# The expert stage reordered: shared expert first, routing weights turned later, second normalised rows by ScalarE

## The chip, the cores and the metric

One core of one Trainium2 chip runs the whole program. Its engines are TensorE (PE), VectorE (DVE), ScalarE (ACT), GpSimd (POOL) and the queue of SyncE (SP), which here issues every DMA. The metric is the device time of one execution in microseconds (us).

## What is computed

The program chains a gated state-space block, a mixture of experts, an attention block and a ternary layer; all in fp32. Rows are 8192 (32 sequences of 256 steps) with 128 features. The change touches the first stage, which computes per row x:

```python
n  = (x - mean(x)) / sqrt(var(x) + 1e-5)           # rows for router and experts
n2 = n * rsqrt(var(n) + 1e-6)                      # second rows, for the state-space block
scores = sigmoid(n @ router.T)                     # 16 experts in 4 groups
group_scores = sum of the best 2 scores of each group; keep the best 2 groups
tidx = best 4 experts of those; tw = scores[tidx] / sum * 2.5
routed = sum_e tw[e] * (silu(n @ gate[e].T) * (n @ up[e].T)) @ down[e].T
shared = (silu(n @ sh_gate.T) * (n @ sh_up.T)) @ sh_down.T
g = silu(routed + shared)
```

and, for the scan that follows, a causal convolution of four taps over n2 @ W_in, the step widths dt, the drives dt * xc, and the diagonals of B and C.

## The kernel before

`expert_phase` cuts the rows into 16 chunks of 512. The 16 experts of width 64 are taken two at a time, so a chunk has NJ = 9 slots of 128 hidden columns: 8 expert pairs and, as slot 8, the shared expert. A slot j is a chain over the engines: PE makes the gate and the up product (`gate_up`, L471 and L472), ScalarE the silu of the gate (`main`, L636), DVE the product of both (`multiplied`, L782), POOL multiplies it with the routing weights spread over the partitions, `cb` (`weighted`, L414; not for the shared expert), and PE adds the down product into `py` (`down`, L483). The buffers `gu`, `sl`, `hb` and `hid` are double, so `gate_up` of slot j waits for the DVE product of slot j - 2, and PE runs `down` of slot j - 2 behind it.

Between the slots the other work of three chunks is woven in by hand, one fixed order per engine. The body for k does the experts of chunk k, the routing and the convolution of chunk k + 1, and the norms of chunk k + 2. There is no planner: each engine runs its own list, with semaphores between them, and a waiting instruction holds all behind it. Bodies run from k = -2 to 15; the first two have no experts, the last two no norms, the last no routing.

What stands where, before the change:
- Norms (`norms_of`, DVE L803 and L805, slot 5): `xn` and `xr` (the second rows), four operations each, after POOL's `roots`, a chain of seven small operations (slot 1). PE turns `xr` (`turn_xr`, L538) behind down 4, ScalarE copies it out (`xrT`, L736) behind silu 7, and PE projects it (`project`, L495) behind down 5. `turn_xn` (L543) ends the body.
- Routing (`routing`, DVE, 35 counted links, slots 1 to 4; each waits for the one before): the weights `c` of chunk k + 1. PE turns them (`turn_c`, L532) in front of gate product 6, ScalarE copies them (`cT`, L727), SP stores 32 KB, waits, and loads them back spread out, in four DMAs of 512 KB (`cb`).
- Step widths: `width_rows`, an abs, a tanh and a log on ScalarE, `softplus` (DVE L828, slot 4 behind the routing), a second tanh, `clamped` and `drive_rows` (L833 and L839, slot 6), and `diagonals` (L821, slots 7 and 8).
- Convolution: ScalarE multiplies eight taps (`scaled`, L652), POOL adds them (`sum_taps`, L440, slots 0 to 5), ScalarE applies the silu (`convolved`, L663).
- PE's small products share two places in PSUM: `one` (turns and logits) and `pair` (projections, widths, turned `xc`), so each user waits until the one before has been copied out. `project` waits until `drive_rows` has read the turned `xc` out of `pair`.

The stage ends when all stores have landed; then the scan starts on all engines at once.

## Time and profile before

| | us |
|---|---|
| median of 3 runs | 1710.32 |
| lowest, highest | 1708.38, 1721.88 |
| the profiled execution | 1705.03 |
| its span | 1703.2 |
| PE busy | 1465.5 (86%) |
| DVE busy | 1393.5 (82%) |
| ACT busy | 1202.6 (71%) |
| POOL busy | 1101.4 (65%) |
| mean granted clock of PE | 0.915 |
| expert stage | 0 to about 687 |

Busy time is a sum over stages with different bounds, so it is read per stretch. In the views below, "idle before" is the time that an engine stood before the instruction, and the arrow names what ended it; PEld is PE's weight load, a name with q the engine's own queue.

### The profile page before, as it was taken

Reading aid. Unit: us, or ns where it says so; the run is one execution under the profiler, and the core shown is the slowest. Engines: PE = TensorE matmul, PEld = TensorE weight load, DVE = VectorE, ACT = ScalarE, POOL = GpSimd, SP = SyncE. Lnnn points to the kernel's source line nnn. Section 1 sums busy time; section 2 is a strip of 40 time slices with the busy share of each in tenths; the row PEclk is TensorE's granted clock in tenths of the full one; section 3 lists DMA queues with packets and bytes.
Section 4 is the critical chain, followed back from the end, with each engine's and each line's share of the span. In section 5 each row is a group of like instructions: output and inputs, shape, how many; then the busy total and the mean of one; then the engine's idle time right before and its main releaser. Section 6 shows DMA issues by size and latency. Waiting matters only on the chain. (4 is left out here: it accounts for less than half of the span.)

```text
span 1703.2 us, 32818 instructions
## 1 busy us (share of the span) xinstructions
PE 1465.5 (86%) x10216; PEld 904.0 (53%) x10216; DVE 1393.5 (82%) x2668; ACT 1202.6 (71%) x1990; POOL 1101.4 (65%) x756
## 2 busy tenths in 40 slices
PE   4988888888888889788988888889888885888888
PEld 2444444444444444455555555555555554777765
DVE  4787788888888886688899998999899974888866
ACT  3555555555555555687889897998888865888874
POOL 3555555555555555777898897988889855555510
PEclk9999999999999999677799897988799887999999
DMA  4455656555555657667556555656556623222103
GB/s 125 119 177 175 188 179 182 182 177 167 167 167 168 186 181 217 165 164 162 154 150 158 155 152 138 158 156 155 139 155 157 153 70 89 75 74 76 47 2 99
DMA packets 274822, 245.41 MB, mean 144 GB/s; under 512 B 22672, under 2 KB 244752, under 8 KB 274704
## 3 DMA queue, kind: packets, MB, share of 16 engines
q1 hardware_dynamic: 274704, 243.97, 51.5%
q8 instruction: 58, 0.95, 0.2%
q14 instruction: 60, 0.49, 0.1%
HBM read 159.48 MB, written 84.41 MB: 143 GB/s over the span
## 5 line engine op out<-in xcount | busy, mean ns | idle before, releaser
L1099 POOL TENSOR_TENSOR s_z<-e_a,s_dtb 128x1024 f32<-128x1024 f32 x168 | 392.3, 2369 | 2.5 <-DMA s_dtb<-dt 2.5
L414 POOL TENSOR_TENSOR m_hid<-m_hb,m_cb 128x512 f32<-128x512 f32 x128 | 201.6, 1575 | 278.7 <-DVE m_hb L782 278.6
L1267 DVE TENSOR_TENSOR s_a<-s_h,s_dA 128x512 f32<-128x512 f32 x512 | 328.1, 684 | 12.0 <-ACT s_dA L1204 12.0
L1204 ACT ACTIVATE s_dA<-s_z 128x512 f32<-128x512 f32 x512 | 288.4, 596 | 54.2 <-DVE s_a L1267 51.8
L1282 DVE TENSOR_TENSOR s_h<-s_a,s_U 128x512 f32<-128x512 f32 x460 | 294.9, 684 | 5.8 <-PE s_U L1125 5.8
L1196 ACT ACTIVATE s_z<-s_z 128x1024 f32<-128x1024 f32 x256 | 266.8, 1042 | 8.1 <-POOL s_z L1099 8.0
L636 ACT ACTIVATE m_sl<-m_gu 128x512 f32<-128x512 f32 x144 | 85.7, 595 | 223.3 <-PE m_gu L472 223.1
L1125 PE MATMUL s_U<-s_dtx,s_bd 32*128 32x256 f32 x1344 | 207.9, 432 | 30.6 <-DVE s_h L1282 26.3
L1099 POOL TENSOR_TENSOR s_z<-e_a,e_dtb 128x1024 f32<-128x1024 f32 x88 | 206.3, 2372 | 0.0
L1125 PEld LDWEIGHTS s_U<-s_dtx,s_bd 32*128 32x128 f32 x1344 | 128.6, 202 | 84.9 <-DVE s_h L1282 30.1
L471 PE MATMUL m_gu<-m_xnT,m_gate_w 128*128 128x512 f32 x288 | 161.7, 645 | 0.8 <-DVE m_hb L782 0.8
L782 DVE TENSOR_TENSOR m_hb<-m_sl,m_gu 128x512 f32<-128x512 f32 x128 | 87.8, 686 | 79.1 <-ACT m_sl L636 74.7
L472 PE MATMUL m_gu<-m_xnT,m_up_w 128*128 128x512 f32 x288 | 152.4, 611 | 0.0
L483 PE MATMUL m_py<-m_hid,m_down_w 128*128 128x512 f32 x288 | 147.3, 594 | 1.7 <-POOL m_hid L414 1.6
L1125 PE MATMUL s_U<-e_dtx,e_bd 32*128 32x256 f32 x704 | 119.4, 464 | 20.6 <-DVE s_h L1282 16.4
L1166 PE MATMUL s_Y<-s_h,s_cd 128*32 128x256 f32 x1344 | 105.7, 469 | 0.0
L1125 PEld LDWEIGHTS s_U<-e_dtx,e_bd 32*128 32x128 f32 x704 | 72.5, 217 | 52.8 <-DVE s_h L1282 21.4
L472 PEld LDWEIGHTS m_gu<-m_xnT,m_up_w 128*128 128x128 f32 x288 | 58.8, 204 | 77.1 <-issue 77.1
L483 PEld LDWEIGHTS m_py<-m_hid,m_down_w 128*128 128x128 f32 x288 | 55.1, 192 | 74.5 <-issue 67.5
L440 POOL TENSOR_TENSOR m_acc<-m_acc,m_tap 128x512 f32<-128x512 f32 x64 | 80.9, 1264 | 5.9 <-POOL m_rstd L433 5.4
L652 ACT ACTIVATE m_tap<-m_xi,m_taps 128x512 f32<-128x512 f32 x128 | 83.4, 716 | 0.0
L1166 PEld LDWEIGHTS s_Y<-s_h,s_cd 128*32 128x32 f32 x1344 | 46.3, 131 | 54.3 <-issue 33.8
(201 smaller groups left out, 2819.7 us busy)
## 6 DMA issues: line engine op xcount, KB each, us to landing
m_cb<-cs SPq DMA_DIRECT2D x64, 512.0 KB, 8.5
bcd<-m_bcd SPq DMA_DIRECT2D x32, 1024.0 KB, 12.1
s_dtb<-dt SPq DMA_DIRECT2D x168, 128.0 KB, 2.9
e_dtb<-dt SPq DMA_DIRECT2D x88, 128.0 KB, 2.9
s_dtx<-dtx SPq DMA_DIRECT2D x84, 128.0 KB, 3.0
s_bd<-bcd SPq DMA_DIRECT2D x84, 128.0 KB, 3.1
s_cd<-bcd SPq DMA_DIRECT2D x168, 64.0 KB, 2.8
G<-m_G SPq DMA_DIRECT2D x16, 512.0 KB, 2.9
```

What stands on the lines that cost most here:

```text
L414: pool.tensor_tensor(hid[:, s], hb[:, s], cb[:, p, j], ALU.mult).then_inc(hid_ok.sem, 1)
L471: pe.matmul(gu[:, s, 0], gate_w[:, j * P:(j + 1) * P], xnT[:, p], start=True, stop=True)
L472: pe.matmul(gu[:, s, 1], up_w[:, j * P:(j + 1) * P], xnT[:, p], start=True, stop=True).then_inc(gu_ok.sem, 1)
L483: pe.matmul(py[:], down_w[:, j], hid[:, s], start=(j == 0), stop=(j == NJ - 1)).then_inc(down_ok.sem, 1)
L782: v.tensor_tensor((hb if j < NJ - 1 else hid)[:, s], sl[:, s], gu[:, s, 1], ALU.mult).then_inc(hb_ok.sem, 1)
L1099: pool.tensor_tensor(z[:, t % ZR].rearrange("p (n d) -> p n d", n=4), a16[:], dtb[j % RING][:, t % 4].unsqueeze(1).broadcast_to([P, 4, DI] ...
L1125: mm = pe.matmul(U[:, t % 2, n // 2, n % 2 * DI:(n % 2 + 1) * DI], bd[s][r, q, n % 2 * P:(n % 2 + 1) * P], dtx[s][r, q], start=True, stop= ...
L1166: mm = pe.matmul(Y[q * B:(q + 1) * B, 0:DI], cd[s][:, q, n * B:(n + 1) * B], h[:, (4 * j + q) % HR, n * DI:(n + 1) * DI], start=False, sto ...
L1196: act.activation(z[:, t % ZR], z[:, t % ZR], ACT.Tanh, scale=-1.0 / 16).then_inc(th_ok.sem, 1)
L1204: act.activation(dA[:, at], z[:, t % ZR, at], ACT.Exp, scale=16.0).then_inc(dA_ok.sem, 1)
L1267: v.tensor_tensor(a[:, at], h[:, (t - 1) % HR, at], dA[:, at], ALU.mult).then_inc(v_ok.sem, 1)
L1282: v.tensor_tensor(h[:, t % HR, at], a[:, at], U[:, t % 2, half], ALU.add).then_inc(v_ok.sem, 1)
```

## The change

- The shared expert becomes slot 0, the expert pairs slots 1 to 8. POOL has nothing to multiply in slot 0 and does the roots and a tap sum there.
- The roots are five links; the last pow (`rms`) stands behind the signal that frees DVE. DVE computes `xn` alone, in slot 3; ScalarE computes `xr` as `xn` times `rms`, behind `gr`. The last two tap multiplications and the halo copy move from there to in front of silu 3.
- The best groups are found by comparing all pairs at once; the routing is 28 links, spread over slots 1, 2, 4, 5 and 6, the last four behind `drive_rows`. `softplus` goes in front of slot 4's links.
- PE turns `xr` between gate product 6 and down 4, and `c` behind `project`, in front of gate product 8. ScalarE copies in that order.
- SP stores `xn` first, then `G`, `g`, `dt`, `dtx`, `xc`, and then the weights, with the loads of `cb` behind them.

```diff
+                if has_norms(kk):
+                    wait(xn_ok, xn_ok.at(k2))
+                    sp.dma_start(rows_of("xn", k2), xn[:]).then_inc(xn_st.sem, 16)
                 if has_routing(kk):
                     wait(G_ok, G_ok.at(k1))
                     sp.dma_start(rows_of("G", k1), G[:]).then_inc(G_st.sem, 16)
                 if has_rows(kk):
                     store_rows(k - 1)
+                if has_experts(kk):
+                    wait(dt_ok, dt_ok.at(k))
+                    sp.dma_start(rows_of("dt", k), dt[:]).then_inc(dt_st.sem, 16)
+                    wait(dtx_ok, dtx_ok.at(k))
+                    sp.dma_start(rows_of("dtx", k), dtx[:]).then_inc(dtx_st.sem, 16)
+                if has_routing(kk):
+                    wait(xc_ok, xc_ok.at(k1, 2))
+                    sp.dma_start(scratch["xc"][:, bass.ds(k1 * MT, MT)].rearrange("(c p) t -> p c t", p=P),
+                                 xc[:, 1 - p]).then_inc(xc_st.sem, 16)
                 if has_routing(kk):
                     wait(cT_ok, cT_ok.at(k1))
                     sp.dma_start(scratch["cs"][bass.ds(k1 * E_ALL, E_ALL), :], cT[:]).then_inc(c_st.sem, 16)
-                if has_norms(kk):
-                    wait(xn_ok, xn_ok.at(k2))
-                    sp.dma_start(rows_of("xn", k2), xn[:]).then_inc(xn_st.sem, 16)
-                if has_routing(kk):
                     wait(c_st, c_st.at(k1))
                     if has_rows(kk):
         ...
                 if has_experts(kk):
-                    wait(dt_ok, dt_ok.at(k))
-                    sp.dma_start(rows_of("dt", k), dt[:]).then_inc(dt_st.sem, 16)
-                    wait(dtx_ok, dtx_ok.at(k))
-                    sp.dma_start(rows_of("dtx", k), dtx[:]).then_inc(dtx_st.sem, 16)
-                if has_routing(kk):
-                    wait(xc_ok, xc_ok.at(k1, 2))
-                    sp.dma_start(scratch["xc"][:, bass.ds(k1 * MT, MT)].rearrange("(c p) t -> p c t", p=P),
-                                 xc[:, 1 - p]).then_inc(xc_st.sem, 16)
-                if has_experts(kk):
                     store_diagonals(k, 0)
         ...
-                if j % 4 == 0:
-                    pool.wait_ge(cb_ld[j // 4].sems[p], cb_ld[j // 4].at(k, p, 2))
+                e = j - 1
+                if e % 4 == 0:
+                    pool.wait_ge(cb_ld[e // 4].sems[p], cb_ld[e // 4].at(k, p, 2))
                     pool.sem_inc(spare, 1)
                 ready(down_ok, down_ok.at(k, j - 1))
                 pool.wait_ge(hb_ok.sem, hb_ok.at(k, j + 1))
-                pool.tensor_tensor(hid[:, s], hb[:, s], cb[:, p, j], ALU.mult).then_inc(hid_ok.sem, 1)
+                pool.tensor_tensor(hid[:, s], hb[:, s], cb[:, p, e], ALU.mult).then_inc(hid_ok.sem, 1)
         ...
-                link(pool.tensor_tensor(rstd[:, 0], pt[:, 0], mhalf[:], ALU.pow))
-                link(pool.tensor_tensor(pt[:, 1], rstd[:, 0], rstd[:, 0], ALU.mult))
+                link(pool.tensor_tensor(rstd[:], pt[:, 0], mhalf[:], ALU.pow))
+                link(pool.tensor_tensor(pt[:, 1], rstd[:], rstd[:], ALU.mult))
                 link(pool.tensor_tensor(pt[:, 2], pt[:, 1], mv[:, :, 1], ALU.mult))
                 link(pool.tensor_scalar(pt[:, 3], pt[:, 2], 1e-6, None, ALU.add))
-                link(pool.tensor_tensor(pt[:, 1], pt[:, 3], mhalf[:], ALU.pow))
-                link(pool.tensor_tensor(rstd[:, 1], pt[:, 1], rstd[:, 0], ALU.mult))
                 pool.sem_inc(rstd_ok.sem, 1)
+                ready(xr_ok, xr_ok.at(k, 0))
+                pool.tensor_tensor(rms[:], pt[:, 3], mhalf[:], ALU.pow).then_inc(rms_ok.sem, 1)
         ...
-                for j in range(NJ - 1):
-                    if has_experts(kk):
+                for j in range(NJ):
+                    if has_experts(kk) and j >= 1:
                         weighted(k, p, j)
-                    if j == 1 and has_norms(kk):
+                    if j == 0 and has_norms(kk):
                         roots(k + 2)
                     if not has_routing(kk):
                         continue
                     if j == 0:
                         ready(xc_ok, xc_ok.at(k1, 0))
-                    for c, t in (((0, 1),), ((0, 2),), ((0, 3),), ((1, 1),), ((1, 2),), ((1, 3),), (), ())[j]:
+                    for c, t in (((0, 1),), ((0, 2),), ((0, 3),), ((1, 1),), ((1, 2),), ((1, 3),), (), (), ())[j]:
         ...
+            def w(j):
+                return (j - 1) % NJ
+
             def gate_up(k, p, j):
                 s = (p + j) % 2
                 pe.wait_ge(hb_ok.sem, hb_ok.at(k, j - 1))
-                pe.matmul(gu[:, s, 0], gate_w[:, j * P:(j + 1) * P], xnT[:, p], start=True, stop=True)
-                pe.matmul(gu[:, s, 1], up_w[:, j * P:(j + 1) * P], xnT[:, p], start=True,
+                pe.matmul(gu[:, s, 0], gate_w[:, w(j) * P:(w(j) + 1) * P], xnT[:, p], start=True, stop=True)
         ...
-                if j < NE:
-                    pe.wait_ge(hid_ok.sem, hid_ok.at(k, j + 1))
+                if j > 0:
+                    pe.wait_ge(hid_ok.sem, hid_ok.at(k, j))
                 else:
-                    pe.wait_ge(hb_ok.sem, hb_ok.at(k, NJ))
+                    pe.wait_ge(hb_ok.sem, hb_ok.at(k, 1))
                 if j == 0:
                     pe.wait_ge(g_ok.sem, g_ok.at(k, 0))
-                pe.matmul(py[:], down_w[:, j], hid[:, s], start=(j == 0), stop=(j == NJ - 1)).then_inc(down_ok.sem, 1)
         ...
             def turn_xr(k):
-                pe.wait_ge(xn_ok.sem, xn_ok.at(k))
+                pe.wait_ge(xr_ok.sem, xr_ok.at(k))
                 for q in range(MQ):
                     mm = pe.transpose(one[:, q * P:(q + 1) * P], xr[:, q], ident[:])
                 mm.then_inc(tp_r.sem, 1)
 
             def turn_xn(k):
+                pe.wait_ge(xn_ok.sem, xn_ok.at(k))
         ...
-                if has_routing(kk):
-                    pe.wait_ge(gr_ok.sem, gr_ok.at(k, 0))
-                    turn_c(k1)
                 if has_experts(kk):
                     gate_up(k, p, 6)
-                    down(k, p, 4)
                 if has_norms(kk):
                     if has_routing(kk):
-                        pe.wait_ge(cT_ok.sem, cT_ok.at(k1))
+                        pe.wait_ge(th_ok.sem, th_ok.at(k1))
+                    if has_rows(kk):
+                        pe.wait_ge(gr_ok.sem, gr_ok.at(k, 0))
                     turn_xr(k2)
                 if has_experts(kk):
+                    down(k, p, 4)
                     gate_up(k, p, 7)
                     down(k, p, 5)
                 if has_norms(kk):
@@ -608,10 +614,16 @@
                     if kk == -1:
                         pe.wait_ge(G_ok.sem, G_ok.at(0))
                     project(k2)
+                if has_routing(kk):
+                    if has_rows(kk):
+                        pe.wait_ge(gr_ok.sem, gr_ok.at(k, 0))
+                    turn_c(k1)
                 if has_experts(kk):
                     gate_up(k, p, 8)
                     down(k, p, 6)
                 if has_norms(kk):
+                    if has_routing(kk):
+                        pe.wait_ge(cT_ok.sem, cT_ok.at(k1))
                     turn_xn(k2)
         ...
+                if has_routing(kk):
+                    for t in range(2, 4):
+                        scaled(k1, 1, t)
+                    halo(k1)
+                if has_experts(kk):
                     main(k, p, 3)
                     act.wait_ge(a_sp.sem, a_sp.at(k, 2))
         ...
-                if has_routing(kk):
-                    for t in range(2, 4):
-                        scaled(k1, 1, t)
-                    halo(k1)
+                if has_norms(kk):
+                    act.wait_ge(xn_ok.sem, xn_ok.at(k2))
+                    act.wait_ge(rms_ok.sem, rms_ok.at(k2))
+                    act.wait_ge(tp_r.sem, tp_r.at(k2, 0))
+                    for q in range(MQ):
+                        ins = act.activation(xr[:, q], xn[:, q], ACT.Copy, scale=rms[:, q:q + 1])
+                    ins.then_inc(xr_ok.sem, 1)
                 if has_experts(kk):
                     main(k, p, 5)
                     act.wait_ge(sp_ok.sem, sp_ok.at(k))
                     act.activation(abf, zf, ACT.Tanh, bias=b_tanh[:, 0:1], scale=A_DT).then_inc(a_dt.sem, 1)
-                if has_routing(kk):
-                    act.wait_ge(c_tp.sem, c_tp.at(k1))
-                    act.wait_ge(c_st.sem, c_st.at(k1, 0))
-                    act.activation(cT[:], one[0:E_ALL], ACT.Copy).then_inc(cT_ok.sem, 1)
+                if has_norms(kk):
+                    act.wait_ge(tp_r.sem, tp_r.at(k2))
+                    act.activation(xrT[:], one[:], ACT.Copy).then_inc(xrT_ok.sem, 1)
                 if has_experts(kk):
                     main(k, p, 6)
                 if has_routing(kk):
                     convolved(k1, 1 - p, 0)
                 if has_experts(kk):
                     main(k, p, 7)
-                if has_norms(kk):
-                    act.wait_ge(tp_r.sem, tp_r.at(k2))
-                    act.activation(xrT[:], one[:], ACT.Copy).then_inc(xrT_ok.sem, 1)
                 if has_routing(kk):
                     convolved(k1, 1 - p, 1)
+                if has_routing(kk):
+                    act.wait_ge(c_tp.sem, c_tp.at(k1))
+                    act.wait_ge(c_st.sem, c_st.at(k1, 0))
+                    act.activation(cT[:], one[0:E_ALL], ACT.Copy).then_inc(cT_ok.sem, 1)
                 if has_experts(kk):
         ...
-                if j == NJ - 1:
+                if j == 0:
                     v.wait_ge(down_ok.sem, down_ok.at(k, j - 1))
-                elif j != 1:
-                    v.wait_ge(hid_ok.sem, hid_ok.at(k, max(j - 1, 0)))
-                v.tensor_tensor((hb if j < NJ - 1 else hid)[:, s], sl[:, s], gu[:, s, 1],
+                elif j != 2:
+                    v.wait_ge(hid_ok.sem, hid_ok.at(k, max(j - 2, 0)))
+                v.tensor_tensor((hb if j else hid)[:, s], sl[:, s], gu[:, s, 1],
                                 ALU.mult).then_inc(hb_ok.sem, 1)
         ...
+                v.wait_ge(xr_ok.sem, xr_ok.at(k, 0))
                 v.wait_ge(xn_st.sem, xn_st.at(k, 0))
                 for q in range(MQ):
-                    v.tensor_scalar(xn[:, q], x_in[:, p, q], mv[:, q, 0:1], rstd[:, 0, q:q + 1],
-                                    ALU.subtract, ALU.mult)
-                    ins = v.tensor_scalar(xr[:, q], x_in[:, p, q], mv[:, q, 0:1], rstd[:, 1, q:q + 1],
+                    ins = v.tensor_scalar(xn[:, q], x_in[:, p, q], mv[:, q, 0:1], rstd[:, q:q + 1],
         ...
-                wn = wins[:]
-                yield link(v.tensor_copy(wn, ahead[:].rearrange("p (q g) -> p q g", g=GROUPS)))
-                for s in (1, 2, 3):
-                    n = GROUPS - s
-                    yield link(v.tensor_tensor(cmp[:, :, 0:n], gs[:, :, 0:n], gs[:, :, s:GROUPS], ALU.is_ge))
-                    yield link(v.tensor_tensor(wn[:, :, 0:n], wn[:, :, 0:n], cmp[:, :, 0:n], ALU.add))
-                    yield link(v.tensor_tensor(wn[:, :, s:GROUPS], wn[:, :, s:GROUPS], cmp[:, :, 0:n], ALU.subtract))
-                yield link(v.tensor_scalar(wn, wn, float(GROUPS - TOPG) - 0.5, None, ALU.is_gt))
-
-                yield link(v.tensor_tensor(r["msk"][:].rearrange("p q (g e) -> p (q g) e", e=4), sc4,
-                                     wins[:].rearrange("p q g -> p (q g)").unsqueeze(2).broadcast_to(
-                                         [P, MQ * GROUPS, 4]), ALU.mult))
+                rivals = gs[:].unsqueeze(2).broadcast_to([P, MQ, GROUPS, GROUPS])
+                own = gs[:].unsqueeze(3).broadcast_to([P, MQ, GROUPS, GROUPS])
+                yield link(v.tensor_tensor(above[:], rivals, own, ALU.is_gt))
+                yield link(v.tensor_tensor(ahead_of[:], rivals, own, ALU.is_ge))
+                yield link(v.tensor_tensor(ahead_of[:], ahead_of[:],
+                                           first[:].unsqueeze(1).broadcast_to([P, MQ, GROUPS, GROUPS]), ALU.mult))
+                yield link(v.tensor_tensor(above[:], above[:], ahead_of[:], ALU.max))
+                yield link(v.tensor_reduce(rank[:].rearrange("p q g -> p (q g)"),
+                                           above[:].rearrange("p q g h -> p (q g) h"), AX.X, ALU.add))
+                yield link(v.scalar_tensor_tensor(r["msk"][:].rearrange("p q (g e) -> p (q g) e", e=4),
+                                                  rank[:].rearrange("p q g -> p (q g)").unsqueeze(2).broadcast_to(
+                                                      [P, MQ * GROUPS, 4]), TOPG - 0.5, sc4, ALU.is_lt, ALU.mult))
         ...
-                yield link(v.tensor_reduce(room[:], r["gt"][:], AX.X, ALU.add))
-                yield link(v.tensor_scalar(room[:], room[:], -1.0, float(TOPK), ALU.mult, ALU.add))
         ...
                     if j == 1:
-                        route(5)
+                        route(2)
                         if has_experts(kk):
                             width_rows(k, 1)
-                    if j == 2 or j == 3:
-                        route(10)
+                        route(2)
+                    if j == 2:
+                        route(6)
+                    if j == 3 and has_norms(kk):
+                        norms_of(k + 2, p)
                     if j == 4:
-                        route(DCH + 1)
                         if has_experts(kk):
                             softplus(k)
-                    if j == 5 and has_norms(kk):
-                        norms_of(k + 2, p)
-                    if j == 6 and has_experts(kk):
-                        clamped(k)
-                        drive_rows(k)
+                        route(4)
+                    if j == 5:
+                        route(5)
+                    if j == 6:
+                        if has_experts(kk):
+                            clamped(k)
+                            drive_rows(k)
+                        route(DCH + 1)
                     if j >= 7 and has_experts(kk):
```

## Rows read from the trace of the kernel before

**Rows 1.** Stretch, length, busy of PE, PEld, DVE, ACT, POOL (xinstructions), clock, DMA share, GB/s.
```profile
369.00:410.05 41.05, 36.07 (x115) 19.29 (x115) 33.37 (x70) 23.07 (x35) 23.00 (x21) 0.96 0.56 171
614.63:651.50 36.87, 34.82 (x110) 18.30 (x110) 30.25 (x55) 22.51 (x34) 19.91 (x14) 1.00 0.62 188
```

**Rows 2.** Who waited for whom, 0 to 560 us: total, times, longest.
```profile
PE m_one L532 <- DVEq L918: 50.3, 14, 8.9
...
PE m_one L538 <- DVE m_xr L805: 27.9, 14, 11.7
DVE m_hid L782 <- PE m_py L483: 27.3, 12, 2.3
PEld m_pair L495 <- DVE m_dtx L839: 14.5, 12, 1.2
```

**Rows 3.** Order of PE's instructions, one body: start, length, operation, [idle before].
```profile
350.17 1.04 PE L520 MATMUL m_pair<-m_ident,m_xc 128*128 128x128 f32 x8
354.44 1.01 PE L532 MATMUL m_one<-m_ident,m_r_c 128*16 128x128 f32 x4 [3.24 <-DVEq L918]
355.25 1.91 PE L471 MATMUL m_gu<-m_xnT,m_gate_w 128*128 128x512 f32 x2
356.96 1.30 PE L472 MATMUL m_gu<-m_xnT,m_up_w 128*128 128x512 f32 x2
...
360.42 0.63 PE L538 MATMUL m_one<-m_ident,m_xr 128*128 128x128 f32 x4 [1.30 <-DVE m_xr L805]
360.88 1.02 PE L471 MATMUL m_gu<-m_xnT,m_gate_w 128*128 128x512 f32 x2
...
364.03 1.95 PE L495 MATMUL m_pair<-m_xrT,m_w_in 128*128 128x512 f32 x4 [0.41 <-ACT m_xrT L736]
```

**Rows 4.** DVE by line and shape, twelve bodies: busy, mean ns.
```profile
L805 DVE TENSOR_SCALAR m_xr<-m_x_in,m_mv,m_rstd 128x128 f32<-128x128 f32 x48 | 27.7, 576 | 0.0
...
L896 DVE TENSOR_TENSOR m_r_sel<-m_r_sel,m_r_gt 128x64 f32<-128x64 f32 x12 | 2.7, 226 | 0.4
```

**Rows 5.** Order of DVE's, then of POOL's instructions, the same body.
```profile
350.91 0.69 DVE L782 TENSOR_TENSOR m_hb<-m_sl,m_gu 128x512 f32<-128x512 f32 x1
...
352.02 0.94 DVE L899 TENSOR_SCALAR m_den<-m_den 128x4 f32<-128x4 f32 x1
...
353.21 1.03 DVE L902 SCALAR_TENSOR_TENSOR m_r_c<-m_r_tw,m_den 128x64 f32<-128x64 f32 x1
...
361.19 0.69 DVE L833 TENSOR_SCALAR m_dt<-m_ab 128x1024 f32<-128x1024 f32 x1
361.97 1.22 DVE L839 TENSOR_TENSOR m_dtx<-m_dt,m_pair 128x1024 f32<-128x1024 f32 x1
...
352.90 1.26 POOL L440 TENSOR_TENSOR m_acc<-m_acc,m_tap 128x512 f32<-128x512 f32 x1
```

**Rows 6.** Order of ScalarE's instructions, the same body and the next.
```profile
348.29 0.60 ACT L636 ACTIVATE m_sl<-m_gu 128x512 f32<-128x512 f32 x1
...
350.17 1.34 ACT L652 ACTIVATE m_tap<-m_xi,m_taps 128x512 f32<-128x512 f32 x2
351.54 0.36 ACT L657 ACTIVATE m_xi<-m_xi 128x192 f32<-128x192 f32 x1
...
376.65 0.22 ACT L688 ACTIVATE m_th<-m_one 128x64 f32<-128x64 f32 x1
```

**Rows 7.** The loads of the tile m_cb, whole execution: issue to landing.
```profile
DMA to landing us min/median/max: 5.0/8.5/11.4
```

**Rows 8.** Order of PE's, then of POOL's instructions at the start.
```profile
33.30 1.01 PE L532 MATMUL m_one<-m_ident,m_r_c 128*16 128x128 f32 x4 [8.93 <-DVEq L918]
...
41.97 1.78 PE L471 MATMUL m_gu<-m_xnT,m_gate_w 128*128 128x512 f32 x2
...
7.82 1.04 POOL L432 TENSOR_TENSOR m_pt<-m_pt,m_mhalf 128x4 f32<-128x4 f32 x1
```

**Rows 9.** Order of DVE's instructions at the stage's end.
```profile
679.53 2.68 DVE L821 TENSOR_TENSOR m_bcd<-m_bc,m_mask 128x2048 f32<-128x2048 f32 x1
```

45 lines of the change are left out of this document (27 added, 18 removed).

## The prediction

> **What bounds the kernel now.** I read the busy time by stretch first, then the list of waits, then the order of instructions on each engine through one chunk. The change touches the expert stage alone (0 to 687 us of the 1703 us span), so the scan and the attention stage keep their time.
>
> The stage repeats a body once per chunk of 512 rows. A full body takes 41.05 us, and in it PE is busy 36.07, DVE 33.37, ScalarE 23.07 and POOL 23.00 [rows 1]. No engine is full, so the reader must look for PE's idle time and for what ends it. The waits name it: PE stands before the turn of the routing weights (`turn_c`, L532) for 50.3 us in 14 bodies, before the turn of the second rows (`turn_xr`, L538) for 27.9 us in 14 (the longest of each, 8.9 and 11.7, lie in the start), and `project` (L495) is held by `dtx` for 14.5 us in 12 [rows 2]. All three are ended by DVE. In one body [rows 3]: the turn of `xc` starts at 350.17, then PE idles 3.24 us; the weights' turn starts at 354.44; 1.30 us idle precede the turn at 360.42, and 0.41 us the projection at 364.03. PE's first half of the body has no idle time worth naming.
>
> The first wait costs more than its length. Behind it the two pieces of the gate product take 1.91 us and those of the up product 1.30, where the same shapes take 1.02 at 360.88 [rows 3]. The granted clock of the stretch is 0.96 where body 14, whose wait is shorter, has 1.00 [rows 1]. By start times, the turn costs 0.81 instead of 0.43, the gate pair 1.71 instead of 0.86, the up pair 1.14 instead of 0.86: about 1.5 us run at the lower of TensorE's two levels.
>
> So PE's **floor** for a full body is 41.05 - 3.24 - 1.30 - 0.41 - 1.5 = 34.6 us. The question is how much of these 6.45 us the new order gives back.
>
> **The change, part by part.**
>
> *Routing chain.* It loses about twelve tiny instructions and gains five (35 counted links become 28). A 128x64 link takes 0.23 us [rows 4]; at 0.2 us each and 0.25 us for the new ones that is 12 x 0.2 - 5 x 0.25 = 1.2 us less DVE time. The chain's last part is moved from slot 4 to slot 6, and `turn_c` from before gate product 6 to behind `project`, 1.72 + 0.43 + 0.86 + 1.72 + 0.86 + 1.72 = 7.3 us of PE work later (a product pair 1.72, a down pair 0.86, a turn 0.43, the projection 1.79, by start times as in [rows 3]).
>
> *Second rows on ScalarE.* DVE loses four 128x128 operations. Unblocked they take 0.34 us each and start 0.26 apart: 1.04 us. The group's mean of 0.576 us shows that they are blocked too [rows 4]. ScalarE gains four copies. No 128x128 copy is in the trace; 128x64 takes 0.22 and 128x192 takes 0.36 [rows 6]. I take 0.3 each, 1.2 us, bounds 0.9 and 1.45. They stand where two tap multiplications and a halo copy stood (1.34 + 0.36 [rows 6]), which move in front of silu 3, where ScalarE was idle; so ScalarE is no later for silu 5.
>
> *DVE blocked by POOL.* A 128x4 operation takes 0.94 us and a 128x64 one 1.03 us, both ending about when a 1.26 us POOL operation ends [rows 5]. I count ten such stalls in a body, about 9 us together. POOL's 14 large operations per body are unchanged. The Trainium skill ("SBUF — State Buffer", "SBUF: two separate sides") says that DVE and GpSimd share a port pair by an exclusive lock, held for the whole instruction; this trace agrees, both rows end with the POOL operation. If the stalls follow the number of POOL operations, as that rule has it, they stay at 9 us; if they followed the number of DVE operations exposed, a third of which go, they would fall by 3 us. I take no fall. DVE's busy time becomes 33.4 - 1.2 - 1.0 = 31.2 us, or 28.2 by the other reading. A body of 36.5 still holds 31.2.
>
> *The late half of a body, laid out* from the turn of `xc` at 350.17 [rows 3]. PE: gate product 6 from 351.0, `turn_xr` 352.8, down 4, gate 7, down 5 until 356.6. ScalarE ends `gr` at 350.2 and the four copies at 351.4, well before 352.8, so the wait of [rows 3] at 360.42 goes; silu 5 ends 352.0. DVE: product 4 is no longer behind ten links (it starts at 350.91 now [rows 5], with its silu done at 348.9 [rows 6]), so it ends at 349.6; softplus (1.22, as the drive product of the same size [rows 5]) 350.8; four links 1.35, and up to 1.0 of stall, 352.2 to 353.2; product 5 352.8 to 353.8; five links 1.35 and 1.0 to 2.0 of stall, with product 6 355.9 to 357.7; clamp 0.69 and drive 1.22 [rows 5], pitch 1.75 together: `dtx` is ready at 357.6 to 359.5. `project` could start at 356.6: it waits **1.0 to 2.9** us. The last four links take 0.95 (up to 2.0), and `project` covers them with 1.79: `turn_c` waits 0 to 0.3. I take 1.9 us of idle time per body: period 34.6 + 1.9 = **36.5**, which is 4.55 less. What is late next is DVE's `dtx`.
>
> *Norms in slot 3.* Four operations of 0.26 us, stalled twice, fit between product 3 and silu 4, which is bound by its table load. `xn` is then ready some 5 us before the copies need it. POOL's `rms` root (one operation of a microsecond) runs behind the signal that frees DVE, hidden by the tap sums. New wait: ScalarE waits for `rms` and `xn` with silu 5 queued behind; both are early, nothing is added.
>
> *Shared expert first.* Its product needs the down product of slot 7 before, which PE issues right behind gate product 0; the wait of DVE on `py` (27.3 us in 12 bodies [rows 2]) lies off PE's path already, so I cost it at nothing; it merely lets the second diagonal start sooner. At the stage's end the last product is now an expert's. There DVE's last diagonal starts at 679.53 and takes 2.68 us [rows 9]; the last expert's POOL operation (1.26) now has to run beside it, in turn, where none stood. I take 2.3 us, once, between 1.3 and 3.9.
>
> *Queues.* SP now issues `dt`, `dtx` and `xc` ahead of the weights' store, and the four `cb` loads last. By the layout `turn_c` is done 4 us before the body ends, the copy adds 0.7, the small store about 2 (an estimate, from the three microseconds of `gr`'s and `G`'s larger stores), and the loads land 8.5 us after issue [rows 7]: the first pair some 8 us into the next body. POOL's first use is about 10 us in, behind the roots and one tap sum, and PE wants the result at 15.8, so landings up to 14 us cost nothing. The diagonal's store and the next `x` load stand behind the loads; their users come a body later.
>
> *Start.* The roots release DVE after five links, a pow (1.04 [rows 8]) and a product earlier: 1.2 us. In body -1 `project` (3.5 us at the lower level) now runs beside the routing chain and not behind it. Now 41.97 - 33.30 = 8.7 us pass from `turn_c` to the first gate product [rows 8]; after the change a copy and a turn (2.7) remain, and the chain ends about 1.5 earlier: 6.0 + 1.5 = 7.5, less 0.5 for margin: 7.0.
>
> **The sum.** 13 full bodies of 41 us: 13 x 4.55 = 59. Body 0, which has the same three waits, a little shorter: 3. Body 14, which lacks the norms and takes 36.87 us [rows 1], has one wait of 1.8: 1.5. Start: 7. End: -2.3. Together 68 us. Against the profiled execution's 1705.0 that gives 1637; the median of the runs is 5.3 above it, so the forecast is **1642**.
>
> **The rivals.**
>
> *A, PE is the bound.* If the stalls fall too, `dtx` arrives in time and the period is 34.6 to 35. For it: half of my layout's stalls are possible, not certain. Against: PE waits for `dtx` already [rows 2]. 13 x 6.3 = 82, with 9 of the rest 91 to 94: 1617. Chance 0.15.
>
> *B, DVE blocked in full.* Five large POOL operations fall into slots 4 to 6. If each blocks a link for its 1.26 us, that is 6.3 us of stalls against the 2 to 4 laid out: `dtx` is 2.3 us later, the period 38.8, with the clock's cost again in part. 13 x 2.25 = 29, and 9: 38 off, 1672. 
>
> *C, slower.* The `cb` loads come too late, since the weights are turned last. The place is POOL's first expert product of a body; what waits for it is down 1 on PE. It begins to cost when the loads land over 14 us after issue, and makes a body slower than 41.05 from about 19 us, 10 above the present median. At 21 us: 13 x 2 = 26 more, 1736. For it: SP's stores of 1.5 MB now stand ahead and the queue is in order. Against: these stores start 4 to 8 us earlier, and the longest landing seen is 11.4 us [rows 7]. Chance 0.05.
>
> *D, nothing to see.* The waits removed come back in another place (product 8 behind the long DVE slots 7 and 0): 1700 to 1715. Chance 0.07.
>
> **How the numbers follow.** Forecast 0.55, A 0.15, B 0.18, C 0.05, D 0.07. A change under about 1% (17 us) can't be told from none here. Faster: forecast, A, B: 0.88, less 0.01 for the edge of B, 0.87; same 0.07; slower 0.06. The forecast's own range, period 35.6 to 37.4, is 1630 to 1654. The range for 8 in 10 takes in most of A and B: 1612 to 1688.
>
> **What would show it.** The after-profile should show bodies of 36 to 37 us at a granted clock of 0.98 to 1.00, no wait of PE before L532's successor over 0.5 us or before the second rows' turn, and one wait of 1 to 3 us before `project`, ended by DVE's `dtx`. DVE busy about 31 us a body. The first gate product at about 35 us. A wait of down 1 on POOL, and of POOL on a DMA, would mean C; DVE stalls over 12 us a body, B. I am wrong if PE's idle time per body is still over 4 us.

## The result, and the profile after

The changed kernel takes 1661.9 us (median of 4 runs, 1660.1 to 1666.0); the kernel before 1709.7 (4 runs). The ratio is 0.971, 95% interval 0.966 to 0.976. The forecast was 1642 with a range of 1612 to 1688: the direction and the mechanism came as forecast, the gain is 48 us where 68 were. The forecast's own narrower range (1630 to 1654) is missed by 8 us.

The profiled execution took 1661.7 us, span 1659.8. First the busy time by stretch, as in [rows 1] (length; busy of PE, PEld, DVE, ACT and POOL with instructions; granted clock, DMA share, GB/s): one full body of the changed kernel.

```profile
149.46:186.94 37.48, 34.55 (x115) 18.59 (x114) 31.77 (x58) 24.27 (x39) 25.71 (x21) 1.00 0.63 190
```

A body takes 37.5 us and not 41.05, and the clock is at 1.00 in it, not 0.96. PE's busy time fell by 1.5 us with the same instructions: what ran at the lower level before. POOL's rose by 2.7 us with the same instructions: its products now run beside DVE's diagonals twice a body (3.25 us each and not 1.26; once before) and once beside softplus (2.19), and no wait of PE comes of it. The list of waits, 0 to 560 us (total, times, longest), answers to [rows 2]:

```profile
PE m_pair L501 <- DVE m_dtx L860: 40.8, 14, 3.0
...
PE m_one L544 <- ACT m_xr L739: 20.0, 2, 11.9
```

The waits before the weights' turn and, but for the two in the start, before the second rows' turn are gone. One is left, before the projection, ended by `dtx`. In PE's order of one body, which answers to [rows 3], it stands alone:

```profile
362.43 0.60 PE L544 MATMUL m_one<-m_ident,m_xr 128*128 128x128 f32 x4
...
369.74 1.98 PE L501 MATMUL m_pair<-m_xrT,m_w_in 128*128 128x512 f32 x4 [2.98 <-DVE m_dtx L860]
371.56 0.60 PE L538 MATMUL m_one<-m_ident,m_r_c 128*16 128x128 f32 x4
```

The reader is to see that the weights' turn (now L538) follows the projection without a gap and in 0.60 us, where it took 1.01 behind a gap of 3.24 before.

What DVE does up to `dtx` in that body (start, length, operation):

```profile
359.29 1.22 DVE L849 SCALAR_TENSOR_TENSOR m_z<-m_z,m_ab 128x1024 f32<-128x1024 f32 x1
360.42 0.40 DVE L901 MAX8 m_top<-m_r_msk 128x8 f32<-128x16 f32 x4
360.86 0.86 DVE L908 TENSOR_TENSOR m_r_le<-m_r_msk,m_top 128x64 f32<-128x64 f32 x1
361.75 1.21 DVE L909 TENSOR_TENSOR m_r_eq<-m_r_msk,m_top 128x64 f32<-128x64 f32 x1
...
364.10 1.20 DVE L913 SCALAR_TENSOR_TENSOR m_r_cum<-m_r_cum,m_room 128x64 f32<-128x64 f32 x1
365.33 1.19 DVE L916 TENSOR_TENSOR m_r_sel<-m_r_cum,m_r_eq 128x64 f32<-128x64 f32 x1
...
368.39 1.22 DVE L860 TENSOR_TENSOR m_dtx<-m_dt,m_pair 128x1024 f32<-128x1024 f32 x1
```

POOL in the same stretch:

```profile
361.59 1.28 POOL L443 TENSOR_TENSOR m_acc<-m_acc,m_tap 128x512 f32<-128x512 f32 x1
363.94 1.27 POOL L417 TENSOR_TENSOR m_hid<-m_hb,m_cb 128x512 f32<-128x512 f32 x1 [1.07 <-DVE m_hb L805]
365.17 1.26 POOL L443 TENSOR_TENSOR m_acc<-m_acc,m_tap 128x512 f32<-128x512 f32 x1
```

From product 4 to the drive DVE has hardly a gap, and four links take 0.86 to 1.21 us where they need 0.23: 3.5 us of stalls. Each of the last three ends 0.1 us behind the POOL operation beside it (362.96, 365.30 and 366.52 against 362.87, 365.21 and 366.43).

By place, from the starts of the first gate products in the two profiled executions (1705.0 and 1661.7 us), the gain is:

| | forecast | measured |
|---|---|---|
| start (first gate product 41.97 to 38.71) | -7.0 | -3.3 |
| bodies 0 to 13 (572.5 to 526.4) | -62 | -46.1 |
| body 14 (33.8 to 38.9) | -1.5 | +5.1 |
| body 15 and the stage's last turn (34.6 to 37.5) | +2.3 | +2.9 |
| expert stage | -68 | -41.3 |
| scan and attention | 0 | -2.1 |

### The profile page after: what moved, and what is told of

Its sections match the earlier page's. It is cut to its first block and busy times, and to the rows that moved or that the text cites. A ratio compares the mean times of both kernels' runs of the same rounds, so it can differ in the third digit from the quotient of the medians.

```text
span 1659.8 us, 32630 instructions
## 1 busy us (share of the span) xinstructions
PE 1445.2 (87%) x10216; PEld 893.7 (54%) x10216; DVE 1368.5 (82%) x2491; ACT 1222.2 (74%) x2054; POOL 1144.1 (69%) x740
## 5 line engine op out<-in xcount | busy, mean ns | idle before, releaser
L417 POOL TENSOR_TENSOR m_hid<-m_hb,m_cb 128x512 f32<-128x512 f32 x128 | 246.9, 1930 | 168.0 <-DVE m_hb L805 160.7
L1151 PE MATMUL s_U<-s_dtx,s_bd 32*128 32x256 f32 x1344 | 212.3, 440 | 29.2 <-DVE s_h L1308 28.9
L477 PE MATMUL m_gu<-m_xnT,m_gate_w 128*128 128x512 f32 x288 | 151.9, 609 | 2.3 <-DVE m_hb L805 2.1
L478 PE MATMUL m_gu<-m_xnT,m_up_w 128*128 128x512 f32 x288 | 148.0, 595 | 0.0
L1151 PE MATMUL s_U<-e_dtx,e_bd 32*128 32x256 f32 x704 | 113.1, 444 | 19.5 <-DVE s_h L1308 15.6
L1192 PE MATMUL s_Y<-s_h,s_cd 128*32 128x256 f32 x1344 | 109.9, 484 | 0.0
L478 PEld LDWEIGHTS m_gu<-m_xnT,m_up_w 128*128 128x128 f32 x288 | 55.2, 192 | 70.0 <-issue 70.0
L1132 POOL TENSOR_TENSOR s_fac<-s_n,s_cst 128x1 f32<-128x1 f32 x26 | 14.3, 549 | 92.2 <-DVE s_n L1312 92.2
```

The costliest lines, as they stand in the source:

```text
L417: pool.tensor_tensor(hid[:, s], hb[:, s], cb[:, p, e], ALU.mult).then_inc(hid_ok.sem, 1)
L477: pe.matmul(gu[:, s, 0], gate_w[:, w(j) * P:(w(j) + 1) * P], xnT[:, p], start=True, stop=True)
L478: pe.matmul(gu[:, s, 1], up_w[:, w(j) * P:(w(j) + 1) * P], xnT[:, p], start=True, stop=True).then_inc(gu_ok.sem, 1)
L1151: mm = pe.matmul(U[:, t % 2, n // 2, n % 2 * DI:(n % 2 + 1) * DI], bd[s][r, q, n % 2 * P:(n % 2 + 1) * P], dtx[s][r, q], start=True, stop= ...
L1192: mm = pe.matmul(Y[q * B:(q + 1) * B, 0:DI], cd[s][:, q, n * B:(n + 1) * B], h[:, (4 * j + q) % HR, n * DI:(n + 1) * DI], start=False, sto ...
```

## The experiments

The theory is that PE's idle time, and the clock that it costs, is the whole gain, and that what is left is `dtx`, made late by routing links that POOL stalls. Against it stand: the gain is DVE's lighter load; ScalarE's part or the order of the experts earns it.

The kernel before was timed again beside each group of runs: its median is 1708.7 us beside e1 to e4, 1705.0 beside e5 to e8 and 1700.8 beside e9 to e12. Each ratio is against those runs. Where medians of different groups are compared, the start of the scan in the profiled executions is the firmer number: 687.3 us in the kernel before, 645.9 in the changed kernel.

**e1, the chain alone.** The kernel before with the 28-link chain, in the old slots:

```diff
-                        route(5)
+                        route(4)
...
-                        route(10)
+                        route(7)
```

> The kernel before, with the shorter routing chain (28 links for 35, in the old slots 1 to 4) and nothing else. Theory 1 (the gain is the hiding of DVE's late results by PE's new order; DVE time itself is cheap): DVE gives c about 1.2 us earlier a body, so PE's wait of 3.24 us before the weights' turn falls to about 2.0 to 2.5, a body to 39.5 to 40, the time to 1685 to 1697. Rival 2 (DVE's load is the bound, so a shorter chain alone brings most of the gain): the stalls go with the links, c is 3 us earlier, a body 37 to 38, time 1660 to 1670.

Measured: 1695.8 us, ratio 0.996 (0.992 to 1.000). One body, and the waits before the two turns in another (120 to 560 us: total, times, longest):

```profile
243.23:284.04 40.81, 36.31 (x115) 19.21 (x114) 30.66 (x62) 22.95 (x35) 23.00 (x21) 0.96 0.59 173
```

```profile
PE m_one L538 <- DVE m_xr L806: 30.8, 11, 2.8
PE m_one L532 <- DVEq L919: 14.9, 11, 1.4
```

DVE loses 2.7 us a body (33.37 to 30.66), and the wait before the weights' turn falls to 1.4, further than theory 1 had it (2.0 to 2.5). The body stays at 40.8 all the same, where theory 1 had 39.5 to 40, since the wait before the second rows' turn grows from 1.3 to 2.8 and the clock stays at 0.96. One body of this run, at 1.00, took 39.2. So rival 2's premise holds in part (2.0 of the 2.7 us are stalls that went with the links, none in theory 1) and its conclusion falls: less work on DVE is worth about a seventh of the gain while PE's order stands (0.4 of 2.9%; the scan starts 6.2 us earlier, of 41.4).

**e2, the weights turned early again.** The changed kernel with

```diff
                     turn_xc(k, p)
+                if has_routing(kk):
...
+                    turn_c(k1)
                 if has_experts(kk):
                     gate_up(k, p, 6)
...
                     project(k2)
-                if has_routing(kk):
...
-                    turn_c(k1)
```

and what the early turn needs: all later links in slot 4, ScalarE's copy behind the tanh.

> The changed kernel, with the turn of the routing weights and their copy put back in front of gate product 6 (the links of slots 5 and 6 then stand in slot 4, behind softplus). Theory 1: PE waits about 6 us for c where it stood behind 7.3 us of other work, and some 1.5 us run at the lower clock level; the wait for dtx goes; a body is 41 to 43 us, the time 1705 to 1745. Rival 2: the place of the turn matters little, since DVE sets the pace; a body stays within 38.5, time under 1680.

Measured: 1720.6 us, ratio 1.007 (1.002 to 1.012). PE's order in one body:

```profile
443.12 1.01 PE L538 MATMUL m_one<-m_ident,m_r_c 128*16 128x128 f32 x4 [4.81 <-DVEq L935]
...
451.16 1.98 PE L501 MATMUL m_pair<-m_xrT,m_w_in 128*128 128x512 f32 x4 [0.47 <-DVE m_dtx L856]
```

Bodies take 41.0 to 42.3 us, and the scan starts at 702.4, 15 us later than in the kernel before. With the shared expert first, the shorter chain and the second rows by ScalarE in place, moving the turn back (and its links with it) takes away the whole gain. The place of the turn is what pays.

**e3, second rows by DVE.** The changed kernel, with in `norms_of`

```diff
+                v.wait_ge(rms_ok.sem, rms_ok.at(k))
+                v.wait_ge(tp_r.sem, tp_r.at(k, 0))
+                for q in range(MQ):
+                    ins = v.tensor_scalar(xr[:, q], xn[:, q], rms[:, q:q + 1], None, ALU.mult)
+                ins.then_inc(xr_ok.sem, 1)
```

and ScalarE's four copies gone.

> The changed kernel, with the second rows made by DVE again (four operations from xn and rms in slot 3), ScalarE's four copies gone. Theory 1: slot 3 had 0.73 us of idle time, the four operations need 1.04 and one stall of about 1, so product 4, softplus and dtx come 1 to 2 us later; PE's wait before the projection grows from 2.9 to 4 to 5 us, a body to 38.7 to 39.5, time 1678 to 1692. Rival 3 (ScalarE's part is for nothing, DVE has room): time within 1658 to 1668.

Measured: 1685.9 us (1683.7 to 1687.5), ratio 0.987 (0.979 to 0.996), 24 us over the changed kernel (the scan starts 24.6 us later). The time is in theory 1's range, but for a reason that it did not give: it had a wait of 4 to 5 us before the projection. Three bodies of this one execution:

```profile
237.22:276.41 39.19, 35.99 (x115) 19.12 (x114) 32.54 (x62) 23.23 (x35) 25.78 (x20) 0.96 0.61 181
...
315.91:356.70 40.79, 37.60 (x115) 19.68 (x114) 32.53 (x62) 23.24 (x35) 25.76 (x20) 0.92 0.58 174
...
552.90:590.45 37.55, 34.56 (x115) 18.59 (x114) 32.39 (x63) 23.23 (x35) 25.71 (x21) 1.00 0.69 211
```

DVE's work is the same in all three, and the wait before the projection is 2.9 to 3.0 us in each, no longer than in the changed kernel. At clock 1.00 the body takes 37.55; the changed kernel's body before its last full one, at 1.00 too, takes 37.28 and the others 37.5. Where the projection falls into the lower level it takes up to 3.78 us and not 1.98, in some bodies with a gate product behind it:

```profile
229.33 3.78 PE L501 MATMUL m_pair<-m_xrT,m_w_in 128*128 128x512 f32 x4 [2.97 <-DVE m_dtx L860]
...
233.75 1.91 PE L477 MATMUL m_gu<-m_xnT,m_gate_w 128*128 128x512 f32 x2
```

So this gave a new theory, 6: behind a wait of that length the clock may or may not fall, and e3 lost by the clock alone.

**e9, e3 with the wait filled.** To test theory 6, PE gets work inside its wait:

```diff
+                if has_norms(kk) and has_experts(kk):
+                    pe.wait_ge(xrT_ok.sem, xrT_ok.at(k2))
+                    for _ in range(2):
+                        pe.matmul(one[:], down_w[:, 0], xnT[:, p], start=True, stop=True)
```

> The kernel of e3 (second rows by DVE), with two extra matmuls of 512 columns on PE in front of its wait for dtx; their result is overwritten unread. They do no useful work and lie inside the wait. Theory 6 (what e3 lost against the changed kernel is the lower clock level behind the same 2.9 us wait, and not DVE's time): the idle time falls to about 1.2 us, the clock stays at 1.00, bodies of 39.2 to 40.8 become 37.5, time 1655 to 1668. If e3's loss is DVE's work, the extra matmuls change nothing or cost time: 1680 or more.

Measured: 1667.0 us (1658.7 to 1668.2), ratio 0.979 (0.974 to 0.983). The medians are 19 us apart, and the scan starts at 647.3 us where it starts at 670.5 in e3, by two matmuls whose result nobody reads. Every body but the first at clock 1.00, such as

```profile
416.52:454.29 37.77, 36.27 (x119) 19.34 (x118) 32.56 (x62) 23.25 (x35) 25.80 (x21) 1.00 0.63 188
```

The 0.3 us over the changed kernel's 37.5 are what DVE's four operations cost in themselves: a wait of 0.3 us of a gate product for DVE, ten or eleven times between 120 and 540 us in e3 and e9 alike and not once in the changed kernel. ScalarE's part of the change is worth these 0.3 us a body, and 1.7 or 3.3 more in bodies whose clock falls without it.

**e4, the shared expert last.** `w(j)` returns `j`, and POOL, `down` and `multiplied` treat slot 8 as before.

> The changed kernel, with the shared expert as slot 8 again, so the spread weights are wanted one slot earlier. Theory 1: the loads are issued at the body's end and land about 9 us later; POOL's first product then waits for them until some 8 to 9 us into the body and ends about 10, while down 0 is wanted at 11.6: it costs PE nothing to 1 us; POOL's roots and sums move back by 1 to 3 us, hidden. Body 37.5 to 38.5; the end gets 2 to 3 us shorter; time 1657 to 1675. Rival 4 (the order of experts is what hides the late weights): PE waits 2 us or more before down 0 in each body, time 1685 or more.

Measured: 1696.6 us, ratio 0.992 (0.988 to 0.997). Theory 1 missed by over 20 us. Rival 4 had the time (1685 or more), but the wait that it gave for it, 2 us before down 0 in each body, is not there: PE waits for POOL's products once between 120 and 540 us, for 0.5 us. The ten runs lie between 1681.9 and 1705.1 us, and the profiled one is the longest. POOL's first product of a body:

```profile
326.34 1.28 POOL L417 TENSOR_TENSOR m_hid<-m_hb,m_cb 128x512 f32<-128x512 f32 x1 [9.36 <-DMA m_cb<-cs]
```

The loads were issued at 318.38 and landed 8 us later, as laid out. POOL is then behind, its operations stall five links of slot 2 where they stall two in the changed kernel, DVE's products come later, and gate product 7 waits 1.09 us for product 5:

```profile
346.56 1.12 PE L477 MATMUL m_gu<-m_xnT,m_gate_w 128*128 128x512 f32 x2 [1.09 <-DVE m_hb L805]
352.29 1.98 PE L501 MATMUL m_pair<-m_xrT,m_w_in 128*128 128x512 f32 x4 [2.89 <-DVE m_dtx L860]
```

The body takes 38.6 us at clock 1.00, but twelve of fourteen are at 0.96 or less and take 39.4 to 41.3.

**e10, e4 with the wait filled** by the same two matmuls.

> The kernel of e4 (shared expert last) with the same two extra matmuls. Theory 6: about 2 of e4's 3 us a body are the clock, and go; the 1.1 us before gate product 7, behind POOL's late first product, stays: bodies of 38.6 to 38.8 at clock 1.00, time 1672 to 1682. If the late weights cost e4 all of it: bodies stay at 40 to 41, time 1690 or more.

Measured: 1674.5 us (1672.1 to 1679.9), ratio 0.986 (0.981 to 0.990); bodies of 38.2 to 39.3 us, all at 1.00; the scan starts at 658.2, in e4 at 679.7. So the order of the experts by itself is worth about 1.3 us a body (38.8 against 37.5), and the clock had added another 1.7 or so in most bodies of e4. I had costed that edit at nothing. Without it the change earns 13 us less (e10, by the medians; the scan starts 12 us later) or 35 less (e4; 34 us later).

**e5, small tap sums.** POOL's six sums of a body cover 4 of 512 columns; the rest of the sums is left out, so the results are not the program's.

```diff
-                pool.tensor_tensor(acc[:, c], ...
+                pool.tensor_tensor(acc[:, c, 0:4], ...
```

> The changed kernel, with POOL's six tap sums of a body cut to 4 of 512 columns (the convolution's sums are left out, so what follows is computed from other numbers; the work of the other engines is the same). Theory 1 (DVE's links are stalled by POOL's large operations in slots 4 to 6, and this makes dtx late): the two sums that fall into the way to dtx cost two to three stalls of about 1 us; without them PE's wait before the projection falls from 2.9 to 0.5 to 1.5 us, a body to 35.3 to 36.3 us, DVE's busy time from 31.8 to 27 to 29. Rival 5 (the wait is ScalarE's late silu 4 behind its table loads, or DVE's bare work): the wait stays at 2.3 or more.

Measured (2 runs, 1613 and 1640 us, the profiled one the longer; only the stage is read, where the clock is 1.00, against the changed kernel's body):

```profile
319.87:355.49 35.62, 34.29 (x115) 18.67 (x114) 26.77 (x58) 24.23 (x39) 19.42 (x21) 1.00 0.67 200
```

```profile
350.66 1.98 PE L503 MATMUL m_pair<-m_xrT,m_w_in 128*128 128x512 f32 x4 [1.33 <-DVE m_dtx L862]
```

DVE falls by 5.0 us a body with its own instructions unchanged, the wait from 2.98 to 1.33, the body to 35.6. The stalls beside the tap sums make `dtx` late by 1.65 of the 2.98 us. Rival 5 falls; the other 1.3 us (DVE's bare work, or the stalls that the expert products still cause) were not taken apart.

**e6, the last body with routing.** Links of body 14 alone, one slot earlier:

```diff
+                    if j == 3 and last:
+                        route(5)
...
-                        route(5)
+                        route(DCH + 1 if last else 5)
```

> The changed kernel, with the links of body 14 alone moved one slot earlier (five in slot 3, which has no norms there, four in slot 4, the rest in slot 5). Theory 1: PE's 3.79 us wait for c in that body and the 2.9 us that run at the lower clock level behind it go; 4 to 6.5 us less in all. If the links stand in the way of products 4 to 6 instead: 0 to 2 us.

Measured: 1657.4 us (6 runs), ratio 0.974 (0.971 to 0.977); by the ratio it can't be told from the changed kernel. The stretch can: from body 14's start to the scan's it takes 76.3 us, in the changed kernel 80.8, which is the 4.5 us expected (its first two bodies, untouched, lost 5 us to the clock in the profiled execution, see the end). In the changed kernel that body has, in PE's order,

```profile
598.06 1.01 PE L538 MATMUL m_one<-m_ident,m_r_c 128*16 128x128 f32 x4 [3.79 <-DVEq L939]
598.87 1.91 PE L477 MATMUL m_gu<-m_xnT,m_gate_w 128*128 128x512 f32 x2
600.58 1.91 PE L478 MATMUL m_gu<-m_xnT,m_up_w 128*128 128x512 f32 x2
```

and in e6 the turn takes 0.60 us with no wait, with 0.58 and 0.17 us before the gate products beside it:

```profile
596.75 0.60 PE L538 MATMUL m_one<-m_ident,m_r_c 128*16 128x128 f32 x4
```

**e7, links behind the drive.** The five links of slot 5 go behind the drive product, the weights' turn behind gate product 8, ScalarE's copy behind silu 8:

```diff
-                    if j == 5:
+                    if j == 5 and not has_experts(kk):
                         route(5)
...
                     project(k2)
+                if has_experts(kk):
+                    gate_up(k, p, 8)
                 if has_routing(kk):
...
                     turn_c(k1)
                 if has_experts(kk):
-                    gate_up(k, p, 8)
                     down(k, p, 6)
```

> The changed kernel, with the five links of slot 5 moved behind the drive product of slot 6 (nine links there), and the turn of the weights one product pair later, behind gate product 8, ScalarE's copy behind silu 8. Theory 1: dtx is 2.9 to 3.2 us earlier, PE's wait before the projection goes to 0 to 0.3; c comes at the same time as now, PE needs it 1.7 us later than it did but 2.9 earlier on the clock: a wait of about 1.0 to 1.3 us takes its place; a body 35.5 to 36, time 1637 to 1647. Rival: product 7, now behind nine links, holds gate product 0 or POOL's product 7, and the down products wait: body 37 or more, time 1655 or more.

Measured: 1629.6 us (1618.1 to 1641.2), ratio 0.954 (0.949 to 0.959), a lower median than laid out. The body is as laid out (35.5 to 36), with no wait over 0.5 us in the place of the old one, and the scan starts at 616.1, 29.8 us earlier than in the changed kernel:

```profile
359.01:394.82 35.81, 34.90 (x116) 18.42 (x115) 31.45 (x59) 24.21 (x39) 25.73 (x21) 1.00 0.67 199
```

```profile
389.96 1.98 PE L501 MATMUL m_pair<-m_xrT,m_w_in 128*128 128x512 f32 x4 [0.38 <-DVE m_dtx L861]
...
393.50 0.60 PE L538 MATMUL m_one<-m_ident,m_r_c 128*16 128x128 f32 x4
```

```profile
388.68 1.22 DVE L861 TENSOR_TENSOR m_dtx<-m_dt,m_pair 128x1024 f32<-128x1024 f32 x1
389.82 1.27 DVE L912 TENSOR_TENSOR_SCAN m_r_cum<-m_restart,m_r_eq 128x64 f32<-128x64 f32 x1
```

DVE has as much work as in the changed kernel (31.45 against 31.77), and by each operation's length against its unstalled one a body has 9.7 us of stalls in both. Two links and the clamp are still stalled ahead of the drive; the five links, 3.3 us with their two stalls in the changed kernel, are behind it, where the first of them, the scan, takes 1.27 us and not 0.28. It is the order on DVE that took the wait before the projection away, since the turn's new place lies behind the projection. What the turn's place is worth by itself was not tested.

**e8, e7 with e6's links.**

> The kernel of the run before, with the links of body 14 early as in the tail run. Theory 1: 4 to 6 us under the run before.

Measured: 1626.0 us (1623.3 to 1633.4), ratio 0.955 (0.951 to 0.959). The scan starts 0.7 us earlier than in e7 (615.4 against 616.1), not 4 to 6. From the last turn of body 13 (0.4 us before body 14's first gate product) to the scan the changed kernel takes 81.3 us, e7 78.2 and e8 77.3: most of the gain was in e7 already, probably since its weights' turn stands a product pair later. The median is 3.6 lower, within what the rest of the kernel varies by.

**e11, the start.** The kernel of e8; in body -1 the norms stand before the links:

```diff
                     if j == 1:
+                        if kk == -1:
+                            norms_of(k + 2, p)
                         route(2)
...
-                    if j == 3 and has_norms(kk):
+                    if j == 3 and has_norms(kk) and kk != -1:
```

> The kernel of e8 (nine links behind the drive, early links in body 14), with body -1's norms in front of its links. Theory 1: in the start xn waits for ten stalled links; without them the second rows are turned 2 to 3.5 us earlier and the projection with them, until the routing chain (which now has the norms ahead, but started only when the scores come) ends last: the first gate product 2 to 3 us earlier; time 1621 to 1625. If the chain's end is later by it: no change, 1626.

Measured: 1625.4 us, ratio 0.957 (0.953 to 0.962). The second rows' turn of body -1 starts at 28.23 (31.18 in the changed kernel), the first gate product at 35.39 (38.71; 39.10 in e8), and the scan at 611.2, 4.1 us before e8's. By the whole time it can't be told from e8.

**e12, one link back in slot 5.** The kernel of e11; in full bodies the first of the links behind the drive, the scan (`tensor_tensor_scan`), goes back in front of it, to slot 5.

> [...] Theory 1: c 0.3 us earlier, dtx as before: 0.2 to 0.4 us a body, 3 to 5 us in all, 1617 to 1622. If product 6 is delayed by it, 0 to 4 us slower than e11.

Measured: 1623.9 us (1621.6 to 1628.3), ratio 0.955 (0.951 to 0.959); bodies of 35.5 us where e11 has 35.85, and the scan starts at 607.1, 4.1 us earlier. The stage gains what theory 1 said (3 to 5 us); the median is 2 us above its range. The scan takes 0.28 us in its old place, where it took 1.27 in e7, e8 and e11 in each body; the stall goes to the next link (1.21 us for 0.23). By the whole time e8, e11 and e12 are one: 4.3 to 4.5% under the kernel before, where the changed kernel is 2.9% under it.

## Why the prediction was right or wrong

*What bounds.* Right: PE's order before late results. e2 shows it, e1 shows that the load does not.

*The floor, 34.6 us.* Right: 37.48 less the one wait of 2.9 is 34.6, and e5 and e7 come to within 1.0 and 1.2 us of it.

*The clock.* I gave back the 1.5 us a body that ran at the lower level, with 1.9 us of wait left. They came back in all full bodies but the last. But in twelve of fourteen bodies of e3, behind a wait as long, they did not. The prediction had nothing to tell the two apart, so this part of the gain was luck.

*The chain.* I took 1.2 us less on DVE for it and no fall of the stalls. By itself (e1) it brought 2.7: 0.7 us of own work and 2.0 of stalls (eight in a body, 7.2 us, for ten and 9.25 before), which lies halfway between the value taken and the one set aside (1.2 + 3). In the changed kernel the value taken holds: ten stalls, 9.7 us, and DVE busy 31.77 where 31.2 was laid out and 28.2 by the other reading. What I took from the Trainium skill ("SBUF — State Buffer", "SBUF: two separate sides"), the exclusive lock held for a whole instruction, agrees with every stalled link above (each ends with the POOL operation beside it) and with e5 (five stalls and 4.8 us with the sums cut). My step from it to "the number of POOL operations sets the stalls" did not follow: e1 has the same POOL operations and fewer stalls. They go by which operations meet.

*The late half of a body.* Right in kind, at its edge in size. `dtx` was to come at 1.0 to 2.9 us of wait, I took 1.9, and it is 2.84 to 2.98. The stalls between product 4 and the drive, laid out as up to 1.0 ahead of product 5 and 1.0 to 2.0 behind it, are 1.6 and 1.9: the first is the term that was too small. Over 13 bodies this term is 13 of the 27 us that the forecast missed in the stage; body 14 is 6.6, the start 3.7, the end 0.6, and 3.0 are body 13, whose projection ran at the lower clock level (3.78 us). Rival B, which differs only in that size, was nearer in time (1672), but its 2.3 us more of wait are not there (0.9 to 1.1 are).

*ScalarE's copies.* 1.28 us for four, where 1.2 was taken. No wait for `rms` or `xn` in full bodies.

*Norms in slot 3.* The four operations take 3.04 us with their two stalls, hidden. Right in full bodies. In body -1, which has POOL's sums and no products, `xn` waited for ten links, and the turn of the second rows came at 31.18: PE stood 8.12 us before it. I had let the projection run beside the chain and not asked when `xn` comes. That is most of the missing half of the start's gain (3.3 for 7.0), and with e11 the first gate product comes 3.3 us earlier. The rest is the chain, which was to end 1.5 us earlier: its last link ends at 33.89, in the kernel before at 33.09, with the norms and as many stalls in it.

*Body 14.* A step that failed. I gave it the gain of the others. It has no second rows, no projection and no `turn_xn`, so what covers the links of slot 6 in a full body is not there: PE stands 3.79 us, then runs the gate, the up and the down product at the lower level. 6.6 us off; e6 gives back 4.5. And the 36.87 us of [rows 1], a stretch cut by eye, run 3.3 us into body 15.

*Shared expert first.* Costed at nothing; worth 1.3 us a body and the clock's share (e4, e10). The price at the end, 2.3, was 2.9.

*Queues, rival C.* Right that the loads hold nobody with the shared expert first: they land 7.7 us after issue in the median. The one wait of POOL for them (5.0 us, body 15) costs PE nothing.

*Rival A* (period 34.6 to 35, 1617) did not come. e7 comes near it, with 35.8 and 1629.6, in a kernel that moves links out of the way and does not remove their stalls.

## What to carry to other kernels

When an engine with a fixed order waits for late results, lay out when each result comes and move its user behind the other work; that paid here (e2, e7), and making the producer faster paid little while a second late result stood behind the first (e1). It paid where one wait was left (e5). Give the producer's queue the same care: of two things that it owes, the one wanted first goes first, small links that another engine stalls go last. And check the first and the last turns of the loop by themselves, since the work that covers a wait may be missing there.

## What the runs showed of the hardware

A wait of PE has two prices, and the second is not fixed. Behind a wait of about 2.9 us the granted clock held at 1.00 (2.4 GHz) in all full bodies of the changed kernel but its last, and fell to the lower level (1.2 GHz) in twelve of fourteen of e3, whose waits are as long (2.83 to 2.98 us). Such a body took 37.3 to 37.6 us at 1.00, 39.0 to 39.6 at 0.96 and 40.7 to 40.9 at 0.92. What decides it was not found. Another execution with the changed kernel's first bodies (e6) lost the clock in the first two:

```profile
38.56:78.49 39.93, 36.18 (x106) 19.02 (x107) 29.03 (x57) 23.40 (x37) 22.44 (x19) 0.91 0.46 121
78.49:117.29 38.80, 35.95 (x116) 19.13 (x115) 31.62 (x59) 24.29 (x39) 25.72 (x20) 0.96 0.61 184
```

Two matmuls of 0.86 us that shorten the idle time to 1.2 us kept it at 1.00 in all but one body (e9, e10). The Trainium skill ("TensorE: Matmul & The Clock Gate", "Part 1: The HAM clock gate") says that the lower level is the default, that activity releases it, and, of a kernel's first matmuls, that their number at it varies from run to run. Here the first two bodies of e6 and of the changed kernel are the same code and took 78.7 and 73.7 us, which agrees and shows it behind the first matmuls too.

A stall between DVE and POOL goes both ways. In the body shown a POOL product that starts at 371.50, beside a DVE diagonal from 371.34 to 373.62, takes 3.25 us; with no such operation beside it it takes 1.26. Whether a link is stalled depends on what runs beside it: the scan takes 0.28 us in the changed kernel, 1.00 in e1 and 1.27 in e7. Three operations of the chain show no stall in this stage in any trace of this case, though many of them begin inside a POOL operation of over 1.2 us: `max8` (797 of them, at most 0.18 us), `tensor_reduce` (94, at most 0.26) and `reciprocal` (29, at most 0.18).

The scan and attention stages, the same code in all kernels, took 1007.3 us of the span in e8, 1013.9 in the changed kernel, 1015.9 before and 1023.3 in e7, with the granted clock at 0.83 to 0.89 in the scan. That is why gains of a few microseconds (e8, e11, e12) are read from the stage and not from the whole time; what sets it was not tested.
